# Exclusive-or codes and minima for two lookups of an audio kernel: ranks of keys, and row numbers of chosen candidates

**Profiler page.** The page is one execution under the profiler, slowest core; times in us unless marked ns, Lnnn a source line. Parts: engine busy times, 40 slices in busy tenths (PEclk is TensorE's granted clock), DMA queues, the critical chain, the costliest instruction groups (busy, mean ns, idle before and its releaser), DMA issues.

```text
span 6783.7 us, 95954 instructions
## 1 busy us (share of the span) xinstructions
PE 4608.1 (68%) x24372; PEld 2808.5 (41%) x24372; DVE 4313.2 (64%) x16637; ACT 2241.0 (33%) x5431; POOL 3138.9 (46%) x3410
## 2 busy tenths in 40 slices
PE   6666671566766767667767676767667767677678
PEld 4344430234444444444444444444444444344445
DVE  4666657665757575757675757575766667676722
ACT  3333330223333333333333333333333333333334
POOL 0011103355555555555555555545464646555552
PEclk8555575788888888887878788888888878788888
DMA  1000001112222222221212121222121212122221
GB/s 37 0 0 0 0 14 48 41 57 64 62 63 61 63 59 63 61 65 56 70 55 65 55 69 56 66 59 65 55 68 57 68 55 70 57 64 60 63 65 36
DMA packets 157914, 354.87 MB, mean 52 GB/s; under 512 B 71716, under 2 KB 75812, under 8 KB 156968
## 3 DMA queue, kind: packets, MB, share of 16 engines
q0 software_dynamic: 96912, 200.31, 10.2%
q1 hardware_dynamic: 60440, 148.26, 7.3%
HBM read 345.68 MB, written 4.61 MB: 52 GB/s over the span
## 4 chain that ended last, share of the span: by engine, by line
PE 21%; DVE 21%; another core or an unknown queue 19%; issue 19%; ACT 5%; DVEq 0%; DMA 0%; ACTq 0%; POOL 0%; POOLq 0%
PE ps L952 20%; DVE topi L1377 3%; DVE w L1563 3%; DVE top L1371 2%; ACT ex L1230 2%; DVE cs L1383 1%; DVE idxf L1539 1%; DVE sc L1383 1%; DVE fin L1371 1%; DVE eq L1500 1%; DVE posi L1377 1%; DVE eq L1508 1%; DVE hot L1535 1%; DVE hot L1530 1%
## 5 line engine op out<-in xcount | busy, mean ns | idle before, releaser
L940 POOL DMA_INDIRECT rows<-table_dram,idxT x3024 | 3051.1, 1009 | 2605.8 <-PE ps L952 1087.9
L1563 DVE SCALAR_TENSOR_TENSOR w<-ps,ex 128x750 f32<-128x750 f32 x1024 | 958.5, 936 | 1343.2 <-remote 489.6
L952 PE MATMUL ps<-w,dtab 128*128 128x375 f32 x4096 | 1698.9, 542 | 9.9 <-issue 8.7
L952 PE MATMUL ps<-rank_dense,half 128*128 128x375 bf16 x1920 | 529.7, 362 | 1002.2 <-DVE w L1563 660.0
L952 PEld LDWEIGHTS ps<-w,dtab 128*128 128x128 f32 x4096 | 867.8, 219 | 441.1 <-issue 186.1
L1230 ACT ACTIVATE ex<-ps 128x750 f32<-128x750 f32 x1024 | 817.7, 799 | 633.2 <-remote 315.6
L952 PEld LDWEIGHTS ps<-rank_dense,half 128*128 128x128 bf16 x1920 | 169.7, 105 | 1493.0 <-DVE w L1563 831.6
L952 PE MATMUL ps<-parts,half 128*128 128x375 bf16 x2176 | 608.1, 363 | 179.6 <-ACT ex L1230 125.3
L363 PE MATMUL ps<-h_moving,early 128*64 128x32 f32 x2250 | 317.8, 297 | 242.5 <-DVE h_moving L456 242.5
L470 POOL COPY states<-n_h 64x32 f32 (+1 forms) x375 | 76.6, 204 | 848.3 <-DVE n_h L459 848.3
L363 PEld LDWEIGHTS ps<-h_moving,early 128*64 128x64 f32 x2250 | 267.8, 219 | 434.2 <-DVE h_moving L456 434.1
(11 more groups left out here) (216 smaller groups left out, 6790.9 us busy)
## 6 DMA issues: line engine op xcount, KB each, us to landing
dtab<-dense_dram SPq DMA_DIRECT2D x256, 512.0 KB
rows<-table_dram,idxT POOLq DMA_INDIRECT x3024
xin<-x_dram SPq DMA_DIRECT2D x16, 187.5 KB
half<-halves_dram POOLq DMA_DIRECT2D x1, 1892.0 KB, 13.4
early<-early_dram SPq DMA_DIRECT2D x1, 1800.5 KB, 9.7
rows_in<-hh SPq DMA_DIRECT2D x16, 93.8 KB, 2.2
rows_in<-uu SPq DMA_DIRECT2D x16, 93.8 KB, 2.2
u_front<-rows_in SPq DMA_DIRECT2D x16, 93.8 KB
```

Of the source, the lines that this page charges most:

```text
L940: nc.gpsimd.indirect_dma_start(out=rows[:, place * GROUP + j, :], out_offset=None, in_=table[:, :], in_offset=bass.IndirectOffsetOnAxis(ap ...
L952: return nc.tensor.matmul(out_, lhsT, rhs, start=start, stop=stop, skip_group_check=open_bank)
L1563: nc.vector.scalar_tensor_tensor(w[:, p % 2, :, :], ps[:, 2:4, 0:T], float(K), ex[:, p % 2, :, :], ALU.is_gt, ALU.mult).then_inc(s_w, 1)
```

**Old kernel.**

| | us |
|---|---|
| median of three executions | 6761.56 (6740.05 to 6761.69) |
| profiled execution: its time | 6785.56 |
| profiled execution: its span, first to last instruction | 6783.7 |
| DVE busy in the span | 4313.2 |
| PE busy in the span | 4608.1 |

**Reference program.**

```python
sim = einsum('pbnhd,pkhd->pbnhk', q, pk_keys)      # two lists of 64 scores
scores, idx = top_k(sim, 16)                       # 16 best keys of either list
index = idx[0][..., :, None] + 64 * idx[1][..., None, :]
score = scores[0][..., :, None] + scores[1][..., None, :]
final_scores, pk_idx = top_k(score, 16)            # 16 best of the 256 pairs
final_indices = take_along_axis(index, pk_idx)
w = softmax(final_scores)
k, v = sum_k w * keys_table[ind], sum_k w * values_table[ind]
```

**Patch.** Both lookups are done with integer codes. A code holds the thing to be matched in its high bits and the answer in its low bits; an exclusive-or with the thing sought leaves the bare answer where they match and a larger number elsewhere, so that a minimum over the list gives the answer.

- Ranks: `codes` = 32 x index + place (list 0) or 32 x index + 16 - count (list 1), 16-bit integers; `keycode` = 32 x key, made once. `miss` is their exclusive-or (2048 elements, 16-bit), which takes the place of comparison and product. Two minima halve it twice (`fold_`), into `miss4` for each head. A new slice `found`, once a tile for all four heads, takes two more minima: one of 1024 elements, in rows of two, and one of 512 elements whose inputs lie four elements apart. PE turns the result with 4 matmuls in place of 16. The weight instruction keeps the exponential where the sum is below 16, no longer where it is above.
- Row numbers: `ci` (32-bit integers) holds the row number with the candidate's position above it, which comes from the constants `firstkey` and `secondkey`. `posx` is the chosen position, shifted alike. `away` is their exclusive-or (1600 elements, 32-bit), `near_` the minimum over 50.
- The planned costs follow, and `SHARE` goes from 3.55 to 3.2.

```diff
-    ("exponents", 0.8), ("counts", 2.2), ("rank_0a", 2.2), ("rank_0b", 1.0), ("weights", 1.0), ("rank_1a", 2.2), ...
-    ("hot_0a", 1.85), ("hot_0b", 1.85), ("hot_0c", 1.9), ("hot_1a", 1.85), ("hot_1b", 1.85), ("hot_1c", 1.9),
+    ("exponents", 0.8), ("counts", 2.2), ("miss_0", 1.25), ("fold_0", 1.15), ("weights", 1.0), ("miss_1", 1.25), ...
+    ("miss_3", 1.25), ("fold_3", 1.15), ("found", 1.45),
+    ("away_0", 1.85), ("near_0", 1.9), ("away_1", 1.85), ("near_1", 1.9),
-SHARE = 3.55
+SHARE = 3.2
...
-                                for a in range(4):
-                                    last = mm(ps[:, 6, h * TT:(h + 1) * TT], eq4[:, h, :, :, a]..., hv["ident"][0:TT, 0:TT], ...)
+                                last = mm(ps[:, 6, h * TT:(h + 1) * TT], found[:, h]..., hv["ident"][0:TT, 0:TT])
...
-                            link(nc.vector.tensor_copy(topb[:], sides[:, :, GH:H, :]))
+                            link(nc.vector.scalar_tensor_tensor(codes[:]..., sides[:, :, GH:H, :]..., float(CODE),
+                                                                hv["place"][0:TT]..., ALU.mult, ALU.add))
                             nc.vector.tensor_tensor(topf[:, 0], topf[:, 0],
-                                                    cst["headoff"][0:TT]..., ALU.add)
-                            link(nc.vector.tensor_scalar(topf[:, 1], topf[:, 1], float(NK), None, ALU.mult))
+                                                    cst["firstkey"][0:TT]..., ALU.add)
+                            link(nc.vector.scalar_tensor_tensor(topf[:, 1], topf[:, 1], float(NK),
+                                                                cst["secondkey"][0:TT]..., ALU.mult, ALU.add))
...
-                            nc.vector.tensor_copy(posf[:], posi[:])
+                            nc.vector.tensor_scalar(posx[:], posi[:], float(ROWCODE), None, ALU.mult)
...
-                            link(nc.vector.tensor_copy(wgt[:, :, 1, :], sel[:, :, 0:K]))
+                            link(nc.vector.tensor_tensor(codes[:, 1], codes[:, 1], sel[:, :, 0:K], ALU.subtract))
...
-                            link(nc.vector.tensor_tensor(eq[:], topb[:, :, h, :]..., hv["iota_keys"]..., ALU.is_equal))
-                            link(nc.vector.tensor_tensor(eq[:], eq[:], wgt[:, h]..., ALU.mult))
+                            link(nc.vector.tensor_tensor(miss[:], codes[:, :, h, :]..., keycode[:]..., ALU.bitwise_xor))
-                            link(nc.vector.tensor_tensor(eq[:, :, :, 0:8], eq[:, :, :, 0:8], eq[:, :, :, 8:16], ALU.add))
-                            folded = nc.vector.tensor_tensor(eq4[:, h], eq[:, :, :, 0:4], eq[:, :, :, 4:8], ALU.add)
+                            link(nc.vector.tensor_tensor(miss[:, :, :, 0:8], miss[:, :, :, 0:8], miss[:, :, :, 8:16], ALU.min))
+                            link(nc.vector.tensor_tensor(miss4[:, h], miss[:, :, :, 0:4], miss[:, :, :, 4:8], ALU.min))
+                        if name == "found":
+                            pairs = miss4[:].rearrange("p h s k a -> p (h s k) a")
+                            link(nc.vector.tensor_tensor(pairs[:, :, 0:2], pairs[:, :, 0:2], pairs[:, :, 2:4], ALU.min))
+                            nc.vector.tensor_tensor(found[:]..., pairs[:, :, 0:1], pairs[:, :, 1:2], ALU.min).then_inc(s_eq, 1)
...
-                                link(nc.vector.tensor_tensor(hot[:], posf[:, h:h + 2, :]..., cst["iota"]..., ALU.is_equal))
-                                link(nc.vector.tensor_tensor(hot[:], hot[:], ci[:, h:h + 2, :]..., ALU.mult))
-                                link(nc.vector.tensor_reduce(idxf[:, h:h + 2, :], hot[:], AX_X, ALU.add))
+                            link(nc.vector.tensor_tensor(away[:], posx[:, h:h + 2, :]..., ci[:, h:h + 2, :]..., ALU.bitwise_xor))
+                            link(nc.vector.tensor_reduce(idxf[:, h:h + 2, :], away[:], AX_X, ALU.min))
...
                 nc.vector.scalar_tensor_tensor(w[:, p % 2, :, :], ps[:, 2:4, 0:T], float(K), ex[:, p % 2, :, :],
-                                               ALU.is_gt, ALU.mult).then_inc(s_w, 1)
+                                               ALU.is_lt, ALU.mult).then_inc(s_w, 1)
```

More of the change, by code:

```diff
@@ L51 @@
 LEN = 15
+CODE = 2 * K
+ROWCODE = GH * NK * NK
 FIELDS = [
@@ L64 @@
 ]
-HALVES = [("pick", CHUNKS * 128), ("moves", 16 * 128), ("drop", 2 * 128), ("iota_keys", NK * K), ("ident", 128), ("rank", K)]
+HALVES = [("pick", CHUNKS * 128), ("moves", 16 * 128), ("drop", 2 * 128), ("iota_keys", NK * K), ("ident", 128), ("place", 2 * DH * K)]
 WIDTH = sum(w for _, w in FIELDS)
@@ L765, in attention @@
         topf = sb("topf", [TT, 2, GH, K])
-        topb = sb("topb", [TT, 2, DH, K], BF16)
+        codes = sb("codes", [TT, 2, DH, K], U16)
+        keycode = sb("keycode", [TT, NK, K], U16)
         cs = sb("cs", [TT, H, CAND])
-        ci = sb("ci", [TT, GH, CAND])
+        ci = sb("ci", [TT, GH, CAND], U32)
         fin = sb("fin", [TT, H, K])
         posi = sb("posi", [TT, GH, K], U32)
-        posf = sb("posf", [TT, GH, K])
-        hot = sb("hot", [TT, 2, K, CAND])
+        posx = sb("posx", [TT, GH, K], U32)
+        away = sb("away", [TT, 2, K, CAND], U32)
         idxf = sb("idxf", [TT, GH, K])
@@ L782, in attention @@
         more = sb("more", [TT, DH, 4])
[L783 to L785 removed]
+        miss = sb("miss", [TT, 2, NK, K], U16)
+        miss4 = sb("miss4", [TT, DH, 2, NK, 4], U16)
+        found = sb("found", [TT, DH, 2, NK], BF16)
         qt = sb("qt", [128, H, T])
@@ L1493, in front @@
                             linked()
-                            link(nc.vector.tensor_copy(wgt[:, :, 1, :], sel[:, :, 0:K]))
-                        if name[:5] == "rank_" and name[6] == "a":
+                            link(nc.vector.tensor_tensor(codes[:, 1], codes[:, 1], sel[:, :, 0:K], ALU.subtract))
+                        if name[:5] == "miss_":
                             h = int(name[5])
                             linked()
[L1498 to L1504, removed]
@@ new lines, in front @@
+                        if name == "found":
+                            linked()
+                            pairs = miss4[:].rearrange("p h s k a -> p (h s k) a")
+                            link(nc.vector.tensor_tensor(pairs[:, :, 0:2], pairs[:, :, 0:2], pairs[:, :, 2:4], ALU.min))
+                            linked()
+                            if not is_first(f, 1):
+                                dve.wait_ge(s_rk, f)
+                            nc.vector.tensor_tensor(found[:].rearrange("p h s k -> p (h s k)").unsqueeze(2), pairs[:, :, 0:1], pairs[:, :, 1:2],
+                                                    ALU.min).then_inc(s_eq, 1)
@@ L1671, in pack_constants @@
     f["mask8"] = np.repeat(np.eye(8, dtype=np.float32), 16, axis=0)
-    f["iota"] = np.broadcast_to(np.arange(CAND, dtype=np.float32), (128, CAND))
     tri = np.where(np.arange(128)[:, None] >= np.arange(TT)[None], 0.0, HIGHEST).astype(np.float32)
     f["causal"] = np.concatenate([np.zeros((128, T), np.float32), tri], axis=1)
-    f["headoff"] = np.broadcast_to(np.arange(GH, dtype=np.float32) * NK * NK, (128, GH))
+    begins, at = [], 0
+    for _, na, nb in SEGMENTS:
+        begins += [at + nb * i for i in range(na)]
+        at += na * nb
+    first = np.arange(GH)[:, None] * NK * NK + np.array(begins)[None] * ROWCODE
+    f["firstkey"] = np.broadcast_to(first.reshape(1, GH * K).astype(np.float32), (128, GH * K))
+    f["secondkey"] = np.broadcast_to(np.arange(K, dtype=np.float32) * ROWCODE, (128, K))
     qpk = w["ffn_Wq_pk"].T.reshape(4, 128, 64)
@@ L1707, in pack_constants @@
          "ident": np.eye(128, dtype=np.float32),
-         "rank": np.broadcast_to(K - np.arange(K, dtype=np.float32), (128, K))}
+         "place": np.broadcast_to(np.concatenate([np.tile(np.arange(K), DH), np.full(DH * K, K)]).astype(np.float32), (128, 2 * DH * K))}
     minus = np.zeros((DH, DH, 128), np.float32)
```

53 lines of the change are left out of this document (25 added, 28 removed).

**Outcome.** The edit saved 3.5% of the run time.

The changed kernel takes 6530.45 us (median of 8 runs, 6513.34 to 6540.63) against 6761.23 us of the kernel before on the same chip (8 runs): a ratio of 0.9654, 95% interval 0.9637 to 0.9672, 3.5% faster. The forecast was 6582 us, 2.7% faster. The number is inside the range; how it comes about is not as forecast, and most of what follows is on that.

A forecast was written before the change was run, and what follows sets the result against it. Neither PE (68% busy) nor DVE (64%) fills the span; the batches are a loop between the two. 6785.6 - 21.1 (prologue) - 158 (fifteen batches) = 6606 us profiled, 6582 us as median; range 6420 to 6690, held at some 0.82.

The forecast's parts named there:

- The prices of the instructions: DVE work of one tile: 8.55 us removed, 1.38 added for `found`, 0.12 for small instructions, net - 7.05 us.
- the second minimum of `found`: 512 elements lying four apart on DVE: taken at 0.696 us, with 1.06 us as the skill's estimate.
- Both rivals with a slow 16-bit operation: 16-bit exclusive-or or minima at f32 rate: one slow, about 6685 us, chance 0.06; both slow, 6796 us, chance 0.10.
- The prologue: Before the first weight nothing but DVE sets the time, so its saving counts in full: - 21.1 us.
- What of it lies on the path: In the fifteen batches with a front, half of DVE's saving counts: 10.6 us of 21.1 a batch, 158 us.
- POOL "stays far from its limit": Claim that POOL, gathering 189 rows in 192 us of a 350 us batch, does not limit the kernel.
- The first rival, "all of it counts": DVE is the bound throughout, so all its saving counts: 338 us less, 6424 us; chance 0.12.
- The control: Last batch, without a front: DVE 154.7 us less busy, 64.2 us shorter, so 0.41 us per us of DVE front work.
- The rival of the long steps: New deal changes the 8 to 18 us steps: one more, 6775 us, chance 0.05; one fewer, 6389 us, chance 0.03.
- The signs that it named: Readings to show the forecast true, among them middle batch near 337 us; wrong if above 344 with DVE down, or below 330.
- The rank product, counted at nothing: PE's rank matmuls fall from 48 to 12 a batch: 3.0 us a batch, at most 45 us, left out of the sum.

The follow-up runs named there:

- twice: The changed kernel with every exclusive-or issued twice, deal and planned costs unchanged: ratio 0.9778 to the kernel before.
- half_deal: The old instructions dealt to steps exactly as in the changed kernel, with every second gather left out: 5519.97 us, ratio 0.8251 to the kernel before.
- half_after: The changed kernel with every second gather left out: 5161.97 us, ratio 0.7721 to the kernel before.
- half_before: The kernel before with every second gather left out (96 of 189 a batch issued): ratio 0.8206 to the kernel before.
- rows_only: The kernel before with only the row numbers found by exclusive-or and minimum, SHARE 3.33: ratio 0.9661 to the kernel before.

**Why the prediction was right, and where it was wrong.**

**The prices of the instructions: right.** Removed 8.55 us a tile, added 1.38 for `found` (measured 0.698 + 0.693 = 1.39); DVE's busy time was to come near 3975 us and is 3995.4, 318 us less in place of 338. The Trainium skill (VectorE: DVE Perf Modes, What auto-detection actually checks) has two elements a cycle for neighbouring 16-bit elements; the integer rows agree with it (1229 ns for 2048). For the second minimum of `found` the prediction gave 1.06 us as an estimate by the Trainium skill (Vector Engine (DVE) Microarchitecture Reference, 5.2 Measured stream behaviour on trn2); the row has 693 ns, and the row decides: inputs of 16 bits that lie four apart pass at 1.03 ns an element above 166 ns here. Both rivals with a slow 16-bit operation are out.

**The prologue: right in kind, too high in size.** - 21.1 us were forecast, 15.9 came in the first weight's start; `twice`, with 25.7 us more work there, moved it by 25.4.

**What of it lies on the path: this step failed.** It had half of the saving count in the batches, 10.6 us of 21.1, because in 15 of 52 steps PE waits for a weight and in 22 neither engine waits, and it took the new deal for neutral: it "keeps the front in the same steps". It does keep the front in the steps 7 to 57, but it is not neutral, and half is too much; the two errors go in opposite directions. The instructions alone bring 1.0% with the old deal, 68 us, where the step and the prologue made 179; in the batches 52 of 317 us count, 0.17 (0.09 to 0.24 by the interval) and not 0.50. The deal, counted at nothing, brings 2.4%, some 160 us. The forecast came within 52 us of the median because a term three times too large stood for one that was left out; that it lies in the range is luck. The sign and the size of the result did not confirm the reasoning; only the crossed kernels could tell.

**POOL "stays far from its limit": also wrong, and the kernels with half the gathers show it behind the other two.** The sentence read POOL's busy time, 192 us of 350, as room to spare. POOL itself has room, but what it issues holds up the others: with half the gathers a batch takes 80 us less, the deal gains nothing and the instructions bring all that DVE saves, with the two provisos given there. The first rival, "all of it counts", describes the kernel without this obstacle: 338 us, and 358 between `half_deal` and `half_after`.

**The control.** The last batch was to stand for front work at 0.41 us of time for each us of DVE. It has 48 gathers fewer as well (141 against 189); at the mean of 0.86 us from `half_before` these alone would be 41 of its 64 us. So it cannot be read as the worth of DVE's work, and the prediction named only DVE and PE in it.

**The rival of the long steps: nearest to what happened.** It said that the rows do not tell what holds the long steps up and that a new deal could make one more or one fewer, at 0.03 for one fewer. That is the direction that the deal took, in several steps and by smaller amounts: step 36 falls from 12.0 to 8.4 us, step 37 from 7.5 to 5.5, step 13 from 9.3 to 6.2 (medians). The earlier trace rows already held a hint: POOL is busy for 10.87 of that step's 17.60 us, more than any other engine. A long step of after, step 30 of the ninth batch, reads the same (columns as in rows 2):

```profile
4018.10:4032.97 14.87, 1.74 (x8) 0.86 (x6) 2.78 (x16) 1.33 (x4) 8.86 (x10) 0.68 0.15 44
```

**The signs that it named.** A middle batch near 337 us: 331.2, still above the 330 at which it was to be called wrong. The last batch at 285 us: 280.0, with no DVE work changed in it (75.86 and 75.91 us). More than 15 of 52 steps with DVE idle before the weight: 20. The rank product, counted at nothing, fell by 2.8 us a batch; no run has it alone, and `rows_only` shows that the gain does not need it.

**What to carry to other kernels.**

When a change edits both the work and the schedule that is worked out from it, cross the two (new work in the old schedule, old work in the new one) before giving the gain to either; here a single number of the schedule brought 2.7% without any new instruction. Where all engines stand at once, look at what the one engine that goes on is doing, even if its busy share is low: halving what it does tells in one run whether it is harmless. And a control from the same kernel is only worth what differs in it, so list all that differs.

**What the runs showed of the hardware.**

- Beside a run of indirect gathers that GpSimd issues 1.25 us apart, the other engines are held up: in the long step shown above results of PE reach DVE 11.9 us and ACT 16.4 us after their matmuls are recorded as done, and in step 30 of the sixth batch of before, beside such a run, DVE's match instructions on `cs` start 0.70 us apart or more where 0.06 to 0.12 us is usual, waiting for nothing that the profile shows. Most of the gathers themselves keep their duration (0.95 us). With half of the gathers left out such late results all but end, and a batch is shorter by 0.86 us for each gather. By what means the gathers act, the issue on GpSimd or the moving of the rows, was not tried.
- Code loading does not explain the step shown above. The Trainium skill (Runtime: NRT & Kernel Launch, Instruction fetch mechanics) says that the sequencer fetches the next block of instructions while it runs the current one, so that a boundary is mostly hidden. The trace agrees: around that step the fetches lie at 6298.5 and 6329.5 us, none within it. And `half_before`, with as many instructions for PE, DVE and ACT, has no step over 7.5 us (medians), where before has some of 8 to 18.
- Exclusive-or and minimum of 16-bit integers run at the rate of bf16 (425, 693 and 1229 ns for 512, 1024 and 2048 elements, 0.52 ns an element), the exclusive-or with two broadcast inputs; those of 32-bit integers run at the rate of f32 (1825 and 1819 ns for 1600).
